# Two attention-and-experts layers on one core: products with values issued for four heads at once, and down products on all 128 rows

## The diff under test

The products of probabilities with values are issued every second slot, for the two pairs of heads that share a sequence, a half and a turn of columns; the four write the four groups of 32 PSUM partitions. The ring of transposed probabilities grows from two pairs to four, and VectorE's copy waits for the products of four slots before. In both expert stages the second of the two down products of a routed block takes all 128 rows of the hidden tile and of the weights, where it took 64.

```diff
+RINGT = 4
...
-        probT = carve("attention", 2, 2, BLK)
+        probT = carve("attention", RINGT, 2, BLK)
...
-                for hh in range(2):
-                    pe.wait_ge(probT_ready.sem, probT_ready.at(t, 2 * s + hh + 1))
-                    r = 32 * rows[hh]
+                pe.wait_ge(probT_ready.sem, probT_ready.at(t, 2 * s + 4))
+                four = [(32 * r, probT[:, (s + n) % RINGT, hh, :]) for n in range(2) for hh, r in enumerate(pair_of(s + n)[3])]
+                for r, pT in four:
                     pe.matmul(ps[r:r + 32, 6 + bb, at:at + SEQ], v0[:, j, ST * bb, mt * P + r:mt * P + r + 32],
-                              probT[:, s % 2, hh, 0:SEQ], start=j == 0, stop=False, skip_group_check=True)
-                for hh in range(2):
-                    r = 32 * rows[hh]
+                              pT[:, 0:SEQ], start=j == 0, stop=False, skip_group_check=True)
+                for r, pT in four:
                     pe.matmul(ps[r:r + 32, 6 + bb, at + P:at + SEQ], v0[:, j, ST * bb + 1, mt * P + r:mt * P + r + 32],
-                              probT[:, s % 2, hh, SEQ:BLK], start=False, stop=j == HPQ - 1,
+                              pT[:, SEQ:BLK], start=False, stop=j == HPQ - 1,
                               skip_group_check=True).then_inc(pv_done.sem, 1)
...
-                if s > LAG:
-                    pv(s - LAG - 1)
+                if s > LAG and (s - LAG) % 2 == 0:
+                    pv(s - LAG - 2)
...
-                    if s >= 2:
-                        dve.wait_ge(pv_done.sem, pv_done.at(t, 2 * (s - 2) + hh + 1))
-                    dve.tensor_copy(probT[:, s % 2, hh, :], ps[:, 4 + hh, 0:BLK]).then_inc(probT_ready.sem, 1)
+                    if s >= RINGT:
+                        dve.wait_ge(pv_done.sem, pv_done.at(t, 2 * (s - RINGT) + hh + 1))
+                    dve.tensor_copy(probT[:, s % RINGT, hh, :], ps[:, 4 + hh, 0:BLK]).then_inc(probT_ready.sem, 1)
...
-                pe.matmul(ps[:, 6 + b % 2, 0:D], hbT[0:64, b % 2, P:2 * P], experts0[0:64, bass.ds(offset[b] + (at + D), D)],
+                pe.matmul(ps[:, 6 + b % 2, 0:D], hbT[:, b % 2, P:2 * P], experts0[:, bass.ds(offset[b] + (at + D), D)],
                           start=False, stop=True).then_inc(y_done, 1)
...
-                pe.matmul(ps[:, 6 + b % 2, 0:D], h4T[0:64, b % 2, P:2 * P], experts1[0:64, bass.ds(offset[b] + (at + D), D)],
+                pe.matmul(ps[:, 6 + b % 2, 0:D], h4T[:, b % 2, P:2 * P], experts1[:, bass.ds(offset[b] + (at + D), D)],
                           start=False, stop=True).then_inc(y4_done.sem, 1)
```

More of the change, by code:

```diff
@@ L587, in pv @@
             def pv(s):
-                bb, mt, j, rows = pair_of(s)
+                bb, mt, j, _ = pair_of(s)
                 if s == 0:
```

## The program it belongs to

```python
scores = einsum('bhqd,bhkd->bhqk', q, k) / sqrt(8)      # causal mask
attn = softmax(scores, axis=-1)
out = einsum('bhqk,bhkd->bhqd', attn, v)
return out.transpose(0, 2, 1, 3).reshape(B, S, 256) @ wo.T + bo
```

```python
h = silu(x @ Wg[e].T) * (x @ Wu[e].T)                   # 176 wide
out_e = h @ Wd[e].T
```

## The kernel as it stood

| what | value |
|---|---|
| time, median of 3 runs | 2058.89 us (2048.46 to 2060.23) |
| time of the profiled execution | 2074.86 us |
| its span | 2073.0 us |
| mean granted clock of TensorE | 0.977 |
| TensorE matmul busy | 1963.5 us (95%) |
| TensorE weight load busy | 1517.9 us (73%) |
| VectorE busy | 1207.0 us (58%) |
| ScalarE busy | 820.1 us (40%) |
| GpSimd busy | 701.6 us (34%) |
| chain that ended last: TensorE, VectorE | 83%, 7% |
| busy in 60 to 560 us: L583, L602, L606 | 101.3, 78.5, 49.3 us |
| busy in 60 to 560 us: L863, L865 | 22.5, 26.0 us |
| mean of one record: L602, L606, L863, L865 | 397, 276, 386, 436 ns |

### Its profile

The page is one execution under the profiler, slowest core; times in us unless marked ns, Lnnn a source line. Parts: engine busy times, 40 slices in busy tenths (PEclk is TensorE's granted clock), DMA queues, the critical chain, the costliest instruction groups (busy, mean ns, idle before and its releaser), DMA issues.

```text
span 2073.0 us, 34692 instructions
## 1 busy us (share of the span) xinstructions
PE 1963.5 (95%) x12078; PEld 1517.9 (73%) x12078; DVE 1207.0 (58%) x2739; ACT 820.1 (40%) x2777; POOL 701.6 (34%) x790
## 2 busy tenths in 40 slices
PE   6999999999987999999999999999999998999976
PEld 4767666766665887888888888888888885666643
DVE  5776777753365576665565656655565563333366
ACT  3656454643332333334334343433434332333321
POOL 2000000310055443455555555555455551000064
PEclk9999999999998998999999999999999998999998
DMA  9500000123232000000000000000001223323233
GB/s 335 199 1 2 1 2 9 52 97 92 82 146 81 1 1 11 6 16 13 8 23 8 20 8 13 18 8 20 10 10 38 72 85 123 95 92 95 89 116 105
DMA packets 75897, 114.16 MB, mean 55 GB/s; under 512 B 9505, under 2 KB 65953, under 8 KB 73089
## 3 DMA queue, kind: packets, MB, share of 16 engines
q1 hardware_dynamic: 66416, 86.38, 12.5%
q0 software_dynamic: 9216, 25.18, 3.7%
q10 hardware_dynamic: 144, 1.05, 0.1%
HBM read 64.86 MB, written 47.71 MB: 54 GB/s over the span
## 4 chain that ended last, share of the span: by engine, by line
PE 83%; DVE 7%; issue 3%; POOL 2%; ACT 2%; DMA 1%; another core or an unknown queue 1%; DVEq 0%; SPq 0%; ACTq 0%; POOLq 0%
PE ps L1248 11%; PE ps L1239 10%; PE ps L1319 6%; PE ps L1632 5%; PE ps L583 4%; PE ps L1274 4%; PE ps L567 3%; PE ps L602 3%; PE ps L1262 3%; PE ps L1261 3%; PE ps L1260 3%; PE ps L1651 2%; PE ps L846 2%; PE ps L1255 2%; PE ps L573 2%
## 5 line engine op out<-in xcount | busy, mean ns | idle before, releaser
L1248 PE MATMUL ps<-weights,work 128*128 128x256 f32 x1024 | 268.6, 396 | 0.0
L1239 PE MATMUL ps<-work,weights 128*128 128x256 f32 x1024 | 244.4, 382 | 0.0
L1542 POOL TENSOR_TENSOR work<-work,rope 128x512 f32<-128x512 f32 x128 | 162.7, 1271 | 192.9 <-ACT work L1396 192.9
L1239 PEld LDWEIGHTS ps<-work,weights 128*128 128x128 f32 x1024 | 186.5, 192 | 21.5 <-DVE work L1452 0.8
L1248 PEld LDWEIGHTS ps<-weights,work 128*128 128x128 f32 x1024 | 183.4, 194 | 25.6
L1548 POOL TENSOR_TENSOR work<-work 128x512 f32<-128x512 f32 x128 | 162.0, 1265 | 5.1
L686 ACT ACTIVATE work<-ps,work 128x128 f32<-128x128 f32 x256 | 95.2, 372 | 150.7 <-DVE work L785 149.8
L445 POOL DMA_INDIRECT xg<-work x96 | 97.7, 1018 | 167.9 <-PE ps L573 155.9
L1827 POOL DMA_INDIRECT work<-yg,work x64 | 62.2, 971 | 271.4 <-DMA yg<-work 234.7
L1452 DVE TENSOR_TENSOR work<-ps,rope 128x512 f32<-128x512 f32 x128 | 87.9, 686 | 85.9 <-ACT work L1396 85.9
L724 DVE COPY work<-ps 128x384 f32<-128x384 f32 x256 | 129.6, 547 | 9.0 <-PE ps L583 8.9
(11 more groups left out here) (221 smaller groups left out, 4354.1 us busy)
## 6 DMA issues: line engine op xcount, KB each, us to landing
work<-xg SPq DMA_DIRECT2D x118, 128.0 KB
yg<-work SPq DMA_DIRECT2D x118, 128.0 KB, 1.7
xg<-work SPq DMA_DIRECT2D x6, 2048.0 KB, 17.0
weights<-in_w SPq DMA_DIRECT2D x8, 1024.0 KB, 10.5
weights<-in_f SPq DMA_DIRECT2D x8, 1024.0 KB, 4.9
weights<-in_f SPq DMA_DIRECT2D x1, 4864.0 KB, 17.2
work<-xn SPq DMA_DIRECT2D x32, 128.0 KB, 2.0
weights<-in_wo SPq DMA_DIRECT2D x1, 2048.0 KB, 8.8
```

Source lines behind the costliest of these rows:

```text
L1239: last = pe.matmul(ps[:, 2, which * SEQ:(which + 1) * SEQ], w1(h, (which * KC + kc) * P, P), xT[:, kc, :], start=kc == 0, stop=kc == KC - 1)
L1248: last = pe.matmul(ps[:, 3, c * 2 * DK:(c + 1) * 2 * DK], xT[:, kc, c * P:(c + 1) * P], w1(h, 2 * KC * DK + kc * 2 * DK, 2 * DK), start=kc ...
L1542: pool.tensor_tensor(qk[:, h % 4, :, :], raw[:, h % 2, :, :], rope[:, 0, :].unsqueeze(1).broadcast_to([P, 2, SEQ]), ALU.mult).then_inc(rot ...
```

## Expected

TensorE, busy 95% of the span, was taken to bound the kernel in both changed places. From 2059 us, 33 for the attention and 26 for the down products came off, giving 2000 us, range 1978 to 2030.

## Measured

The edit saved 3.4% of the run time.

The changed kernel takes 1986.61 us (median of 4 runs, 1980.78 to 1987.71), against 2058.43 us before (4 runs, 2048.46 to 2060.23). The ratio is 0.9655, with a 95% interval of 0.9619 to 0.9691: 71.8 us faster. The profiled execution took 1987.71 us.

The account below looks back on a forecast made before the run.

Parts of the forecast that it names:

- four column groups overlap as two do: First attention, products with values: one visit for two slots costs about 1.0 us in place of two of 0.77.
- a saved pair of shape changes gives 0.15 us on top: First attention: one pair of array shape changes goes per two slots, about 0.15 us beyond the shorter visit.
- VectorE costs the attention 5 us, which leaves 33: First attention: slots without products run shorter than VectorE's reductions and copies, so 5 us off 38, leaving 33.
- The lower granted clock: Whole span: denser TensorE lowers clock 0.977 to 0.94, adding some 75 us, about 2075; slower by over 1% 0.04.
- the down products give 0.25 us a block, less 3 us: Routed blocks, both expert stages: 0.25 us in each of 118, 29 us; counted 26, as the second may hide some.

## Review

### Why the prediction was right, with several terms of the wrong size

The prediction was 2000 us, faster by 59; measured were 1986.61 us, faster by 72. The causes were the forecast ones: four column groups that stream at once in the first attention, and no change of the array's shape in the down products of the routed blocks. The larger part of the gain is the second: with the down products' change alone the kernel was 44 us faster (2011.1 us), with the attention's alone 28 us (2027.3 us).

- **That four column groups overlap as two do: right, and better than allowed.** A visit for four heads takes 0.79 us, as one for two heads did (0.77). With the four heads put into two groups the visit took 1.42 us and the kernel 2015.4 us, though it made as few visits. The forecast allowed 1.0 us for a visit, too much by 0.21 us in each of 64 visits, 13 us.
- **That a saved pair of shape changes gives 0.15 us on top: not so.** The transposes take 0.75 us until the next group starts, be it products with values (before) or scores (in a slot without products). The whole saving is in the visit itself: 128 x 0.77 - 64 x 0.79 = 48 us, where the forecast had 38. Of the 0.75 us that a visit for four saves against two visits for two, 0.12 come from the halved number of visits, as the visit of 1.42 us in two groups shows, and 0.63 from four groups at once.
- **That VectorE costs the attention 5 us, which leaves 33: too small a cost, 28 us measured.** The mechanism was right: about 20 of the 48 us come back, the larger part through VectorE's copies. The second head's transposes stood still for 0.16 us in each pair of slots, some 10 us in all, until VectorE had copied that head's probabilities of the slot before. Outside of this steady pause, transposes and products with values waited 10.9 us for the same copies, where they had waited 3.6. With VectorE's copy cut from 384 to 256 columns, and TensorE's work the same, the kernel took 1971.6 us, 15 less; 9 of these are the copy's by the turns of two executions with like clocks (384.8 against 393.8 us), and the rest goes with the clock.
- **The lower granted clock: it came in part, and far from the size of the strong case against.** The case against took 0.94 over the whole span and 75 us; over the whole span it was 0.977 before and 0.978 after. But over the stretch of the attention it fell from 0.99 to 0.96. The second turn was 95.5 us where the clock was full and 100.0 us in another execution with 0.95, so such a dip takes back some 4.5 us of a turn's 8. The third turn was only 3.4 us shorter than before, 4.7 less than the last turn's 8.1, while its clock fell from 0.97 to 0.92. By the price seen in the second turn, this clock accounts for nearly all of the missing 4.7 us (an estimate). VectorE works for the router in that turn, but it did so before too. With the new attention, in two executions (third turns of 107.9 and 106.2 us), stretches at half clock began behind waits for VectorE of 0.85 and 2.3 us; whether such waits bring it about was not tried.
- **That the down products give 0.25 us a block, less 3 us: the step that was mis-sized most.** It is 0.34 us a block: 0.09 in the step between the two products, 0.20 in the one behind them, and 0.05 in the next transposes, which the sum left out. It had also allowed 0.45 us for a product among its like, where 0.43 was measured. And nothing was hidden in the second stage: its 79 blocks gave 26.1 us by their first and last gate and up, 0.33 us each. Over 118 blocks the term is 40 us, where 26 were taken.
- **What the 0.34 us are.** With both down products on 64 rows a block took 2.83 us, exactly as with one on 64 and one on 128, and the kernel 2023.9 us. So the second product was slow for its neighbours' sake: the array changed from 128 rows to 64 and back. The Trainium skill, in "TensorEngine Tiling (Array Packing)", Key Properties, states that a change of tiling mode, not of tile, drains TensorE. The trace agrees as far as it shows this: the weight load, which otherwise runs under the product before it, waits for 0.33 us at each change.

That the sum came out within 14 us is partly luck, because the errors partly cancel: 5 us too much for the attention (the visit was cheaper than forecast, VectorE and the clock dearer), and 14 to 18 too little for the down products.

### What to carry to other kernels

A product on fewer rows than its neighbours saves nothing and costs two changes of the array's shape, here 0.34 us together; if the pad is zero and the weights behind it are finite, take the full rows. Products that fill 32 of the output's 128 partitions are to be brought together until all four groups are in use, in whatever order; collecting them only to come by less often gained nothing here (2015.4 us with two groups in half the visits, against 2011.1 without the attention's change). When TensorE's work becomes uneven from step to step, compare the shortest step, and not the mean, with what the engine beside it needs in each: the slack of 0.66 us a slot was real, and the transposes behind a slot without products still waited. Before a stretch's shortfall is put down to an engine, compare the granted clocks of the two executions there: 0.05 less was worth some 4.5 us of a turn of 100.

### What the runs showed of the hardware

- Products in different column groups start out of the order of their issue. With two pairs issued one behind the other, the second pair's products of 256 columns started by 393.86 us, ahead of the first pair's of 128 columns at 394.01, and the visit took 0.80 us (to the next scores at 394.36) in place of twice 0.77. The Trainium skill, in "TensorE: Matmul & The Clock Gate", Part 3, has matmuls start and end in strict program order; this trace shows otherwise for starts in different column groups, and the measurement decides. Of the ends it says nothing, as those are modelled.
- The pause of the weight load overstates a change of shape: a block had two pauses of 0.33 us, and lost only 0.34 us to both together. Among products of one shape the weight load runs about 0.2 us ahead of its product (453.48 against 453.69 us), so part of a pause is only this lead given up.
- The granted clock dropped to half (1.2 in place of 2.4 GHz) for some 3 to 14 us at a time within the attention, at some places in one execution and not in another. In the changed kernel one such stretch began in the third turn just after 280 us, behind 0.85 us in which the transposes waited for VectorE. In each row stand the stretch and its length in us, the busy time of TensorE, its weight loads, VectorE, ScalarE and GpSimd (with the number of instructions), the granted clock, and the DMA share and rate:

```profile
278.00:280.00 2.00, 1.15 (x10) 0.71 (x8) 2.00 (x5) 1.24 (x7) 0.00 (x0) 1.00 0.00 0
280.00:282.00 2.00, 1.73 (x11) 1.20 (x9) 1.97 (x6) 0.94 (x6) 0.00 (x0) 0.62 0.00 0
282.00:284.00 2.00, 2.00 (x14) 1.50 (x16) 1.83 (x7) 1.26 (x7) 0.00 (x0) 0.50 0.00 0
```

The matmuls stay busy for the whole of a stretch at half clock, so the busy share alone does not show it. Nor is a wait needed just ahead of it: in the kernel before, one began after 272 us (clock 0.59 from 272 to 274 us), with the matmuls busy for the whole of the 10 us ahead, the last 1.85 us with 16 products of 8 columns for the router (from 270.11 us). The same 16 products stood ahead of the stretch in the second turn of the changed kernel (from 155.33 us, half clock from 158 us on), and in the execution with both down products on 64 rows they ran at the same place (from 154.75 us) with no fall of the clock. What sets it off was not tried.
